# Moving the five lower taps of a 5x5 depthwise convolution from VectorE to GpSimd, joined with TensorE's taps once per pair

### Which function is being tuned?

```python
def _L3_conv_ref(x, ...):                     # x: group-normed input
    qk = _conv1x1_bn(x, w_qk, ...)
    vv = _conv1x1_bn(x, w_v, ...)
    pp = conv_general_dilated(vv, w_pe, (1, 1), [(2, 2), (2, 2)],
                              feature_group_count=C)   # depthwise 5x5
    pp = _bn(pp, pe_g, pe_b, pe_m, pe_v)
    ...
    attn = softmax(einsum('bhdn,bhdm->bhnm', q, k) * hd ** (-0.5))
    o = einsum('bhdm,bhnm->bhdn', v, attn)
    ...
    return _conv1x1_bn(o + pp, w_proj, ...)
```

### What does the change do?

VectorE no longer does the five lower taps. GpSimd makes each as a product of 128x512 (a whole pair) and adds it into `acc` with a second instruction, so a pair takes five products and four sums; each sum waits for its product. VectorE adds the PSUM bank of TensorE's taps once per pair (`join_pos`), at the step where its first tap stood. GpSimd's order changes: values by area of a pair, its lower taps, then two shifted inputs, then the next pair. The lower taps of pair `j` from 2 on wait until `add_pos` has read the slots of pair `j - 2`.

```diff
+        tap_out = take(2 * 2 * HW).rearrange("p (r t y x) -> p r t y x", r=2, t=2, y=W)
...
                  " qsub_ready qexp_ready   qsm_ready q_mm q_ready "
                  "lT_mm lT_ready l_mm  a_mm ctxT_ready "
                  "amax_ready arec_ready att_ready cw_mm mix_ready y1out_mm  "
-                 "het_mm q3_mm q3_ready kv3_mm k3_ready km_ready kms_ready v3_ready areas_ready va_mm va_ready pe_mm acc_start acc_step "
+                 "het_mm q3_mm q3_ready kv3_mm k3_ready km_ready kms_ready v3_ready areas_ready va_mm va_ready pe_mm low_step acc_ready "
                  "s_mm smax_ready ssub_ready e3_ready e3T_mm e3T_ready o_mm orec_ready ob_ready oT_mm opp_ready "
                  "y3out_mm xt_ready yout_ready dve_small").split()
         S = {n: sem(n) for n in names}
...
 
                 if dx == 0:
                     pe.wait_ge(v4_ready[j % 2], 16 * 16 * (j // 2 + 1))
-                    claim(pe, ("pe", j), acc_start, 2 * j + 2, "pos")
+                    claim(pe, ("pe", j), acc_ready, j + 1, "pos")
                 n = where[("pe", j)]
                 for c in range(4):
                     last = mm(bank(n)[32 * c:32 * c + 32, :], w4[:, c % 2, dx, :],
...
                     dst = va[half, t % VA].rearrange("p c b h s e -> p (c b h) s e")
                     v.tensor_copy(dst[:, :, s, 0:HD], src[half]).then_inc(va_ready, 1)
 
-            def tap(t, i):
-                dy, dx = DVE_TAPS[i]
-                win = v_pad[:, t, dy:dy + W, dx:dx + W]
-                a = acc[:, t % 4, :].rearrange("p (y x) -> p y x", y=W)
-                if i == 0:
-
-                    dve.wait_ge(pe_mm, t // 2 + 1)
-                    q = t % 2
-                    prev = bank(where[("pe", t // 2)], q * HW, (q + 1) * HW).rearrange("p (y x) -> p y x", y=W)
-                    done_sem = acc_start
-                else:
-                    if i == 1:
-                        dve.wait_ge(acc_start, t + 1)
-                    else:
-
-                        dve.wait_ge(acc_step, (ND - 1) * 2 * (t // 2) + 2 * (i - 2) + t % 2 + 1)
-                    prev, done_sem = a, acc_step
-                v.scalar_tensor_tensor(out=a, in0=win, scalar=pe_w[:, 5 * PE_ROWS + i:5 * PE_ROWS + i + 1], in1=prev,
-                                       op0=ALU.mult, op1=ALU.add).then_inc(done_sem, 1)
+            def join_pos(j):
+                dve.wait_ge(pe_mm, j + 1)
+                dve.wait_ge(low_step, (2 * NL - 1) * (j + 1))
+                both = acc[:, 2 * (j % 2):2 * (j % 2) + 2, :].rearrange("p t n -> p (t n)")
+                v.tensor_tensor(both, bank(where[("pe", j)]), both, ALU.add).then_inc(acc_ready, 1)
 
             def softmax_max(w):
                 dve.wait_ge(s_mm, w + 1)
...
 
             def add_pos(t):
                 dve.wait_ge(oT_mm, t + 1)
-                dve.wait_ge(acc_step, (ND - 1) * 2 * (t // 2 + 1) - 1 + t % 2)
+                dve.wait_ge(acc_ready, t // 2 + 1)
                 if t >= 2:
                     dve.wait_ge(y3out_mm, t - 1)
                 v.scalar_tensor_tensor(out=opp[:, t % 2, :], in0=bank(where[("oT", t)], 0, HW), scalar=bn_t[:, BNPE:BNPE + 1],
...
                 if w < NT:
                     softmax_max(w)
                 for jj in range(CH):
-                    i = w - 8 * jj - 6 - pos_step(jj)
-                    if 0 <= i < ND:
-                        tap(2 * jj, i)
-                        tap(2 * jj + 1, i)
+                    if w == 8 * jj + 6 + pos_step(jj):
+                        join_pos(jj)
                 if w < NT:
                     softmax_in(w)
                 if w in (1, 2):
...
                                    v_pad[:, t, 2:18, 2:18].rearrange("p (s c y) x -> p c s y x", s=2, c=2))\
                         .then_inc(areas_ready, 1)
 
+            def lower_taps(j):
+
+                pool.wait_ge(het_mm, CH)
+                if j >= 2:
+                    pool.wait_ge(opp_ready, 2 * j - 2)
+                a, at = acc[:, 2 * (j % 2):2 * (j % 2) + 2, :].rearrange("p t (y x) -> p t y x", y=W), (2 * NL - 1) * j
+                for i, (dy, dx) in enumerate(LOW_TAPS):
+                    win, w = v_pad[:, 2 * j:2 * j + 2, dy:dy + W, dx:dx + W], pe_w[:, 5 * PE_ROWS + i:5 * PE_ROWS + i + 1]
+                    if i == 0:
+                        g_.tensor_scalar(a, win, w, None, ALU.mult).then_inc(low_step, 1)
+                    else:
+                        if i >= 3:
+                            pool.wait_ge(low_step, at + 2 * i - 3)
+                        g_.tensor_scalar(tap_out[:, i % 2], win, w, None, ALU.mult).then_inc(low_step, 1)
+                        pool.wait_ge(low_step, at + 2 * i)
+                        g_.tensor_tensor(a, tap_out[:, i % 2], a, ALU.add).then_inc(low_step, 1)
+
             values_by_area(0)
             gn_power(3, 1)
-            for t in range(NP):
-                shifted_input(t)
-            for j in range(1, CH):
-                values_by_area(j)
+            for j in range(CH):
+                if j:
+                    values_by_area(j)
+                lower_taps(j)
+                shifted_input(2 * j)
+                shifted_input(2 * j + 1)
 
 
         @block.sync
```

More of the change, by code:

```diff
@@ L69 @@
 STEPS_MORE = 13
-DVE_TAPS = [(dy, dx) for dy in range(PE_ROWS, 5) for dx in range(5)]
-ND = len(DVE_TAPS)
+LOW_TAPS = [(dy, dx) for dy in range(PE_ROWS, 5) for dx in range(5)]
+NL = len(LOW_TAPS)
 def level_step(jj, s):
@@ L305, in program @@
          amax_ready, arec_ready, att_ready, cw_mm, mix_ready, y1out_mm,
-         het_mm, q3_mm, q3_ready, kv3_mm, k3_ready, km_ready, kms_ready, v3_ready, areas_ready, va_mm, va_ready, pe_mm, acc_start, acc_step,
+         het_mm, q3_mm, q3_ready, kv3_mm, k3_ready, km_ready, kms_ready, v3_ready, areas_ready, va_mm, va_ready, pe_mm, low_step, acc_ready,
          s_mm, smax_ready, ssub_ready, e3_ready, e3T_mm, e3T_ready, o_mm, orec_ready, ob_ready, oT_mm, opp_ready,
```

### What did one profiled run look like?

One profiled execution on the slowest core, in us unless ns is written; L12 is line 12 of the kernel. 1 busy time (PEld: TensorE's weight loads), 2 busy tenths in 40 slices (PEclk: granted clock), 3 DMA queues, 4 the chain that ended last, 5 costly groups with the idle time before them and its releaser, 6 DMA issues. The chain is left out here.

```text
span 272.7 us, 6247 instructions
## 1 busy us (share of the span) xinstructions
PE 214.0 (78%) x2408; PEld 134.6 (49%) x2408; DVE 186.3 (68%) x521; ACT 130.0 (48%) x326; POOL 30.2 (11%) x56
## 2 busy tenths in 40 slices
PE   0377897575499869988829996689889959999963
PEld 0345664324375556677616753335544625464641
DVE  2575443537699599198895556775788695779892
ACT  1025378613264468889700222477467364633510
POOL 1836000000100100000011010290010010000000
PEclk9999999957599999999977999599999997999995
DMA  6920000000000000000000004334024114400012
GB/s 198 386 116 2 1 2 1 0 0 2 0 0 0 4 0 0 2 1 2 4 0 2 2 2 106 86 86 111 1 65 112 23 24 103 111 20 23 2 26 51
DMA packets 8237, 11.46 MB, mean 42 GB/s; under 512 B 1552, under 2 KB 7824, under 8 KB 7952
## 3 DMA queue, kind: packets, MB, share of 16 engines
q1 hardware_dynamic: 8208, 11.07, 14.5%
HBM read 4.77 MB, written 1.05 MB: 21 GB/s over the span
## 5 line engine op out<-in xcount | busy, mean ns | idle before, releaser
L1454 ACT ACTIVATE region<-psum 128x512 f32<-128x512 f32 x32 | 19.0, 592 | 23.1 <-PE psum L716 23.1
L1448 ACT ACTIVATE region<-region 128x512 f32<-128x512 f32 x32 | 20.1, 628 | 19.0 <-DVE region L1197 19.0
L1190 DVE TENSOR_REDUCE smax<-psum 128x8 f32<-128x512 f32 x32 | 21.9, 684 | 10.1 <-PE psum L707 10.0
L1506 POOL TENSOR_TENSOR small<-small 128x4 f32<-128x4 f32 x8 | 8.1, 1017 | 151.5 <-DVE small L833 151.5
L716 PEld LDWEIGHTS psum<-const,region 128*128 128x128 f32 x128 | 14.6, 149 | 19.4 <-ACT region L1448 11.6
L716 PE MATMUL psum<-const,region 128*128 128x128 f32 x128 | 21.8, 295 | 1.5 <-ACT region L1454 1.5
L688 PE MATMUL psum<-region,w 128*32 128x512 f32 x160 | 21.7, 612 | 1.2 <-ACT v_pad L1433 1.2
L1197 DVE TENSOR_TENSOR region<-psum,smax 128x512 f32<-128x512 f32 x32 | 22.0, 687 | 0.6
L731 PE MATMUL psum<-va,region 128*64 128x18 f32 x512 | 20.6, 214 | 0.0
L731 PEld LDWEIGHTS psum<-va,region 128*64 128x64 f32 x512 | 17.5, 138 | 5.4 <-issue 5.4
L642 PE MATMUL psum<-xn_pad,weight 64*64 64x256 f32 x288 | 17.6, 380 | 0.0
(11 more groups left out here) (171 smaller groups left out, 450.1 us busy)
## 6 DMA issues: line engine op xcount, KB each, us to landing
region<-v_pad SPq DMA_DIRECT2D x64, 80.0 KB, 2.1
weight<-weight_in SPq DMA_DIRECT2D x1, 1568.0 KB, 12.9
const<-const_in SPq DMA_DIRECT2D x1, 1042.0 KB, 9.7
X<-x SPq DMA_DIRECT2D x4, 256.0 KB, 5.4
out<-xn_pad SPq DMA_DIRECT2D x16, 64.0 KB, 2.0
weight<-weight_in SPq DMA_DIRECT2D x1, 918.0 KB, 7.0
const<-const_in SPq DMA_DIRECT2D x1, 64.0 KB, 3.4
param<-param_in SPq DMA_DIRECT2D x1, 43.0 KB, 2.6
```

Of the source, the lines that this page charges most:

```text
L1190: v.tensor_reduce(smax[:, w, :], src, X_AXIS, ALU.max).then_inc(smax_ready, 1)
L1448: a.activation(e3[:, u % NE, :], s_sub[:, u % NE, :], ACT.Exp, scale=HD ** -0.5).then_inc(e3_ready, 1)
L1454: a.activation(e3T[:, u % NE, :], bank(where[("e3T", u)]), ACT.Copy).then_inc(e3T_ready, 1)
```

### How fast was the old version?

| what | value |
|---|---|
| time, median of 3 runs (lowest to highest) | 275.76 us (271.6 to 277.4) |
| time of the profiled execution | 274.51 us |
| its span | 272.7 us |
| busy over the span: PE, DVE, ACT, POOL | 78%, 68%, 48%, 11% |
| DVE waiting from 180 us to the end, for PE line 707 / 731 / 748 / 742 / 678 | 9.2 / 4.0 / 2.5 / 2.3 / 1.6 us |
| DVE line 1197, 128x512, two inputs, one in PSUM | 687 ns |
| DVE line 1184 with its input in PSUM, 8 times | 474 ns |
| POOL line 1518 / 1523, products of 128x25 / 128x5 | 372 / 350 ns |
| start of `add_pos` (line 1218) of tiles 1 and 3 | 218.84 and 244.32 us |
| start of the last softmax subtraction (line 1197) | 256.49 us |
| start of the last output addition (line 1226) | 269.13 us |

### What happened to the run time?

Slower: a run takes 3.3% more time than it did.

| what | before | after |
|---|---|---|
| time, median | 274.17 us (4 runs) | 282.08 us (4 runs, 281.58 to 282.77) |
| ratio after / before, 95% interval | | 1.0333 (1.0289 to 1.0377): slower |
| span of the profiled execution | 272.7 us | 279.8 us |
| busy over the span: PE, DVE, ACT, POOL | 78%, 68%, 48%, 11% | 78%, 63%, 47%, 29% |

The account below looks back on a forecast made before the run. TensorE and VectorE were taken to limit the last block in turns, with TensorE's gaps bounding the gain. The sum 6.5 + 2 - 6 gave about 2 us longer: 278 us, range 271 to 288 us.

Parts of the forecast that it names:

- GpSimd's price: Lower taps on GpSimd: 1.7 us for a product, 1.35 us for a sum, about 15 us for a pair.
- The first wait: Pair 1's copies wait behind pair 0's taps and two shifted inputs until about 194 us: 6 to 7 us lost.
- The second wait: Pair 2's taps wait for tile 1's addition, then hold pair 3's copies 15 + 2.6 us, taking back VectorE's gain.
- The third wait: Pair 3's taps start after tile 3's addition, about 14 us ahead of the last join, and lie on the path.
- The gain: VectorE, freed of 16 us, turns 1 to 2 us per pair into time, about 6 us in all.

### Why the prediction missed: the slow clock behind the waits was left out

**The main cause.** The change made the kernel 7.9 us slower (274.17 to 282.08 us, ratio 1.0333, interval 1.0289 to 1.0377) because GpSimd's copies by area of the next pair's values, which TensorE transposes, stand behind the lower taps in GpSimd's queue, TensorE runs dry waiting for them, and its clock then falls to half. With nothing altered but GpSimd's order, so that the copies of pairs 1 and 3 come ahead of the taps that held them up, the changed kernel took 270.12 us, 12.0 us less, and 1.1% less than the kernel before (ratio 0.9893, interval 0.9847 to 0.9939). Conversely, the kernel before with its taps left on VectorE and only the copies of pair 1 delayed took 283.03 us against 273.44 us. A little over half of what the late copies cost is the waits themselves, the rest the slow clock behind them.

**GpSimd's price, a little high.** The prediction took 1.7 us for a product, 1.35 us for a sum and 15 us for a pair; they took 1.58, 1.29 and 13.3 us. The Trainium skill, "GPSIMD Engine Reference", section 3.1, has 4497 ns for such an addition of 2048 elements; scaled to 512 that is an estimate of 1.12 us, and the measured 1.29 us decides.

**The first wait, right in kind, mis-sized.** The prediction had VectorE take the values of pair 1 6 to 7 us later, because the copies wait for the taps of pair 0 and two shifted inputs. The traces show 4.7 us (187.85 to 191.53 us, with 0.99 us for an earlier start of the stage).

**The second wait, right.** The copies of pair 3 behind the taps of pair 2 were to take back what VectorE had gained since the addition of tile 1. They did: from that addition to the values of tile 6 VectorE took 16.6 us (224.00 to 240.59 us) against 16.7 us before. The sum has 2 us that the prediction doesn't work out or divide between this wait and the next. Measured against the addition of tile 2, VectorE took the values 2.1 us later, and 0.5 us more was lost up to its next maximum.

**The third wait, off the path.** The taps of pair 3 were named as a third place on the path. They ended at 266.65 us, and the last join began at 267.27 us with no idle time of VectorE before it: near the path, but not on it.

**The gain, too high.** Of 16 us of freed VectorE time, about 6 us were to become time. The traces give 4.8 us back. Of this, 2.2 us fall between the additions of tiles 1 and 2 (13.64 us before, 11.47 us after), where the kernel before ran at half clock from 224.9 to 228.3 us and the changed one did not. By the medians, once the copies are early, the gain is 3.3 us (273.44 to 270.12 us). The reason given was right: TensorE was busy for 58.1 of 64 us before and 60.2 us with early copies, so VectorE mostly waits for it.

**The step that failed.** The sum was 6.5 + 2 - 6, a little over 2 us longer. Its measured terms are 4.7 + 2.6 - 4.8 = 2.5 us. That this is nearly the same sum is luck: a first wait and a gain that were both put too high cancel. The step that failed is that the prediction let the late copies cost only their waits and put the slower TensorE behind a wait at nothing. After the two waits TensorE ran at 1.2 GHz, for about 6.2 and 6.8 us, and by the traces this cost 2.5 and 3.1 us, together 5.6 us; with it the sum is 8.1 us, and the medians differ by 7.9 us. With TensorE kept busy by unused products during the two waits, and the copies as late as ever, the clock stayed full and the changed kernel took 277.41 us (275.01 to 279.83), 4.7 us less. VectorE then reached its next maximum 4.26 us after the first late values and 4.88 us after the second, against 6.76 and 7.97 us at half clock. Reading only the waits of a trace left out nearly half of what the late copies cost.

The Trainium skill, "TensorE: Matmul & The Clock Gate", Part 1, says of this clock that "the default state is throttled, and activity releases the throttle". The first wait agrees with it: a clock of 1.00 before, 3.9 us with no matmul, then 0.50 until about 197 us. The second is less plain. In the changed kernel the clock fell behind a wait of 2.5 us (1.3 us after TensorE had begun to work again), and with only pair 1's copies moved ahead (271.78 us) it stayed at 1.00 behind a wait of the same length. Why is open. So is how much the unused products themselves did: an earlier slow stretch left TensorE about 2.7 us of first wait to fill in that trace, and the second wait may have kept its clock without them. That 2.5 and 3.1 us come back where the clock stays full is shown; what keeps it full is not.

**Ruled out.** Slower engines through GpSimd's traffic are no cause: with the copies early and all taps on GpSimd, the upper-tap matmuls took a mean of 611 ns (612 before; 679 in the changed kernel, with its half-clock stretches), and in the changed kernel VectorE's subtractions took 690 ns (687 before).

### What carries over to other kernels?

Work that is moved to a near-idle engine joins that engine's queue: look first at which small instruction stands behind it and who waits for that one, and put what feeds the busiest engine ahead of it. Here the order alone made the difference between 282.08 and 270.12 us. When a change lets TensorE run dry, count beside the wait a possible stretch at half clock behind it; here two such stretches cost 2.5 and 3.1 us behind waits of 3.9 and 2.5 us. And where TensorE is nearly full, as here (60.2 of 64 us with early copies), time freed on VectorE turns mostly into VectorE's own waits.

### What did the hardware show that was not expected?

A GpSimd product of one tensor by a per-partition scalar (1.58 us for 128x512) took longer than the sum of two tensors of that shape (1.29 us), and a plain copy of 128x256 took 0.41 us where a per-partition addition of that shape took 0.93 us. And the clock behind TensorE's wait for pair 3's copies differed between two kernels that waited 2.5 us each: 0.50 in one, 1.00 in the other. In the kernel before, a wait of only 1.8 us (until 223.44 us) was followed by 0.50 from about 224.9 us. So the length of the one wait does not settle it; what does is open.
